# Moving two weight loads of an eight-core RWKV and expert layer ahead of a phase boundary, and adding drains behind TensorE groups

### What does this kernel compute?

```python
# _L0_attn_ref: an RWKV block
xn = _ln(x, ln1_g, ln1_b)
xp = _shift(xn)
k = (xn * mix_k + xp * (1.0 - mix_k)) @ Wk
v = (xn * mix_v + xp * (1.0 - mix_v)) @ Wv
r = jax.nn.sigmoid((xn * mix_r + xp * (1.0 - mix_r)) @ Wr)
wkv = _wkv(k, v, time_decay, time_first)          # a scan over the 2048 tokens
x = x + r * wkv @ Wo
yn = _ln(x, ln2_g, ln2_b)
yp = _shift(yn)
kk = jnp.square(jax.nn.relu((0.5 * yn + 0.5 * yp) @ Wfk))   # Wfk: 1024 x 4096
rr = jax.nn.sigmoid(yn @ Wfr)
return x + rr * (kk @ Wfv)                                   # Wfv: 4096 x 1024
# around it
x = _layernorm(x + _L0_attn_ref(x, ...))
x = _layernorm(x + _L0_ffn_ref(x, ...))   # 8 experts, 1024 x 1024, top 2 of 8,
                                          # all 8 computed and weighted
```

### What was edited?

Quarters 0 and 1 of Wfk are now issued by GpSimd after the mixes of the last chunk of phase 1 and ahead of that chunk's other GpSimd work; the issue waits until all K and V matmuls of that chunk are done. Behind the last Wfv matmul of each chunk of phase 2 (8 times) TensorE drains, and VectorE's evacuation waits for the drain. In phase 3 the same is done behind each expert pair and chunk (16 times).

```diff
     for c in range(NC1):
         l1_mixes(c)
+        if c == NC1 - 1:
+            pre01 = [(cKMM, 8 * NC1), (cVMM, 8 * NC1), (cMIXK, 8 * NC1),
+                     (cMIXV, 8 * NC1), (cMIXR, 8 * NC1), (cDX, 8 * NC1)]
+            for q in (0, 1):
+                P.op("gpsimd", lambda e, q=q: e.dma_start(
+                    Wfk_q[q][:], bass.AP(Wfk_h.tensor, q * D,
+                                         [[F, 128], [128 * F, NT], [1, D]])),
+                    waits=pre01, incs=[(cWFKQ[q], 16)], tag=f"wfkq{q}")
         l1_chunk(c)
...
-        for q in (0, 1):
-            P.op("gpsimd", lambda e, q=q: e.dma_start(
-                Wfk_q[q][:], bass.AP(Wfk_h.tensor, q * D,
-                                     [[F, 128], [128 * F, NT], [1, D]])),
-                waits=ph1_w, incs=[(cWFKQ[q], 16)], tag=f"wfkq{q}")
         for q in range(4):
             P.op("gpsimd", lambda e, q=q: e.dma_start(
                 Wfv_q[q][:], bass.AP(Wfv_h.tensor, q * 8 * 128 * D,
...
                         P.op("tensor", f_ffc, waits=(ff_w if i == 0 else []),
                              incs=([(cFFJ, 1)] if i == NT - 1 else []),
                              tag=f"ffc{c}_{i}")
+                    P.op("tensor", lambda e: e.drain(), incs=[(cFFD, 1)],
+                         tag=f"ffdr{c}")
...
-                         waits=[(cFFJ, 32 * (c + 1)), (cRR, 8 * (c + 1)),
+                         waits=[(cFFD, c + 1), (cRR, 8 * (c + 1)),
                                 (cX2E, max(0, 8 * c + i - 1))],
...
                             P.op("tensor", f_pmc,
                                  waits=(pm_w if i == 0 else []),
-                                 incs=([(cPMM, 1)] if i == NT - 1 else []),
                                  tag=f"pmmc{p}_{c3}_{i}")
...
                         P.op("tensor", f_bias,
                              waits=([(cRWT, 16), (cGB, cGB.n)] if i == 0
                                     else []),
-                             incs=([(cPMM, 1)] if i == NT - 1 else []),
                              tag=f"pbias{c3}_{i}")
+                P.op("tensor", lambda e: e.drain(), incs=[(cPMM, 1)],
+                     tag=f"pmdr{p}_{c3}")
```

### What does the profiler show before the change?

The page is one execution under the profiler, slowest core; times in us unless marked ns, Lnnn a source line. Parts: engine busy times, 40 slices in busy tenths (PEclk is TensorE's granted clock), DMA queues, the critical chain, the costliest instruction groups (busy, mean ns, idle before and its releaser), DMA issues.

```text
span 3380.4 us, 29539 instructions; the slowest of 8 cores (3356.9 to 3380.4 us)
## 1 busy us (share of the span) xinstructions
PE 1703.8 (50%) x9808; PEld 987.8 (29%) x9808; DVE 788.5 (23%) x1693; ACT 513.7 (15%) x1316; POOL 332.5 (10%) x599
## 2 busy tenths in 40 slices
PE   1444445445326454554545463614445778887733
PEld 0222223223114242333334242512223333333200
DVE  1444333444201111111101111001223222223133
ACT  0211222211211112121211111202210000000021
POOL 1222221221200100000000000011110000000000
PEclk9767676777659696978888797965556889998855
DMA  8200000000560000000000000041121142312011
GB/s 138 37 26 26 25 25 3 24 26 13 92 107 1 25 5 21 12 15 25 1 26 0 26 1 25 1 112 50 50 75 7 7 57 9 56 7 32 2 50 50
DMA packets 80678, 108.94 MB, mean 32 GB/s; under 512 B 9866, under 2 KB 46730, under 8 KB 80530
## 3 DMA queue, kind: packets, MB, share of 16 engines
q0 software_dynamic: 22000, 44.07, 8.3%
q1 hardware_dynamic: 58530, 62.98, 8.1%
HBM read 121.74 MB, written 25.17 MB: 43 GB/s over the span
## 4 chain that ended last, share of the span: by engine, by line
PE 43%; DVE 17%; ACT 11%; DMA 11%; issue 10%; POOL 2%; another core or an unknown queue 2%; ACTq 2%; DVEq 1%; SPq 0%; POOLq 0%
PE bk L618 11%; PE bk L1310 9%; PE bk L1000 8%; PE bk L1326 5%; DMA x_hbm<-x2cr 3%; ACT kk L979 3%; DMA xnew_hbm<-xnr 3%; PE bk L395 2%; PE bk L310 2%; DVE kk L985 2%; DMA xstg<-xT 2%; DVE ACC L1353 2%; PE bk L400 2%; PE bk L315 2%
## 5 line engine op out<-in xcount | busy, mean ns | idle before, releaser
L1000 PE MATMUL bk<-kk,Wfv_q 128*128 128x256 bf16 x1984 | 263.0, 276 | 281.1 <-DVE kk L985 281.1
L1310 PE MATMUL bk<-Zb,WexpR 128*128 128x512 bf16 x1280 | 313.7, 411 | 121.8 <-DVE Zb L1286 121.8
L1000 PEld LDWEIGHTS bk<-kk,Wfv_q 128*128 128x128 bf16 x1984 | 179.0, 98 | 365.2 <-issue 345.1
L985 DVE TENSOR_TENSOR kk<-kk 128x256 bf16<-128x256 bf16 x256 | 74.8, 292 | 854.5 <-ACT kk L979 854.5
L618 PE MATMUL bk<-ym,Wfk_q 128*128 128x256 bf16 x2048 | 273.3, 278 | 1.4 <-ACT rtmp L950 1.3
L1310 PEld LDWEIGHTS bk<-Zb,WexpR 128*128 128x128 bf16 x1280 | 132.4, 104 | 302.9 <-issue 175.5
L618 PEld LDWEIGHTS bk<-ym,Wfk_q 128*128 128x128 bf16 x2048 | 203.6, 100 | 30.2 <-issue 3.4
L979 ACT ACTIVATE kk<-bk 128x256 bf16<-128x256 f32 x256 | 98.2, 384 | 660.7 <-PE bk L618 660.7
L1353 DVE TENSOR_TENSOR ACC<-bk,ACC 128x512 f32<-128x512 f32 x128 | 78.0, 680 | 454.1 <-PE bk L1326 337.9
L1326 PE MATMUL bk<-Zb,WexpR 128*128 128x512 bf16 x768 | 167.7, 379 | 0.0
L618 PE MATMUL bk<-xm_k,Wk_sb 128*128 128x256 bf16 x512 | 77.3, 301 | 174.6 <-DVE xm_k L597 130.6
(11 more groups left out here) (131 smaller groups left out, 2245.7 us busy)
## 6 DMA issues: line engine op xcount, KB each, us to landing
WexpR<-WexpT POOLq DMA_DIRECT2D x8, 2048.0 KB, 21.8
Wfk_q<-Wfk POOLq DMA_DIRECT2D x4, 2048.0 KB, 57.0
x_c<-xT SPq DMA_DIRECT2D x8, 1024.0 KB, 6.7
xnew_hbm<-xnr SPq DMA_DIRECT2D x64, 128.0 KB, 1.8
xnin<-xnew_hbm SPq DMA_DIRECT2D x8, 1024.0 KB, 5.6
Wfv_q<-Wfv POOLq DMA_DIRECT2D x4, 2048.0 KB, 66.2
x_hbm<-x2cr SPq DMA_DIRECT2D x64, 128.0 KB, 1.8
x2in_oc<-x_hbm SPq DMA_DIRECT2D x4, 2048.0 KB, 8.9
```

Source lines behind the costliest of these rows:

```text
L985: lambda e, jj=jj: e.tensor_tensor(kk2[jj % 2][:, 0:C2], kk2[jj % 2][:, 0:C2], kk2[jj % 2][:, 0:C2], ALU.mult),
L1000: inst = e.matmul(bt[:, off:off + C2], Wfv_q[q][:, (j % 8) * D + i * 128: (j % 8) * D + i * 128 + 128], kk2[jj % 2][:, 0:C2], start=(jj == ...
L1310: inst = e.matmul(bk[i][:, 0:CM], wbuf[:, kt * D + i * 128: kt * D + i * 128 + 128], Zb[ei][:, kt * CM: kt * CM + CM], start=(ei == 0 and ...
```

### How long did it take before?

| what | value |
|---|---|
| time, median of 2 runs | 3409.31 us (3407.87 to 3410.75) |
| profiled execution, its own time | 3381.98 us |
| its span on the slowest core (core 5) | 3380.4 us |
| spans of the 8 cores | 3356.9 to 3380.4 us |
| mean granted TensorE clock, per core | 0.758 to 0.763 |
| busy TensorE matmul / VectorE / ScalarE / GpSimd | 50% / 23% / 15% / 10% |
| chain that ended last: TensorE / VectorE / ScalarE / DMA / issue | 43% / 17% / 11% / 11% / 10% |

### What did the forecast say?

The prediction took the core to be bound by weight loads at the boundary between phases 1 and 2. It summed 3409.3 - 29 (queue) + 2 (stores) + 2.5 (drains) = 3385 us, range 3368 to 3404.

### What happened to the run time?

Faster: a run takes 0.76% less time than it did.

The kernel with the change takes 3379.26 us (median of 32 runs, 3357.59 to 3416.86) against 3407.8 us (31 runs) for the kernel before. The ratio is 0.9924 with a 95% interval of 0.9904 to 0.9943: 26 us faster (19 to 33), 0.8%. The ratio leaves out executions in a slower state, in which the cores of a die show a lower clock, so it is not quite that of the two medians. The prediction was 3385 us.

What follows compares the result with a forecast made beforehand.

Steps and rivals of the forecast that it cites:

- What bounds the boundary: Between phases 1 and 2: TensorE waits for Wfr, last of seven loads of 14.4 us each; two fewer save 29 us.
- The early loads are through before the boundary: End of phase 1: two loads start at about 843 us, take 29 us, and end before the other five are issued.
- "I count nothing": Last chunk of phase 1: GpSimd's eight held-back wkv products, 0.7 us each, are done by about 852 us as before; no cost.
- 2 us for the stores that share the DMA engines with the loads: End of phase 1: early loads share the DMA engines with the first of eight stores, estimated to cost 2 us.
- 2.5 us for 24 drains: Phases 2 and 3: drains lie on the path ahead of the evacuation; 0.1 us each, 2.5 us allowed.
- The clock as the way to the other side: First chunk of phase 2: shorter rest loses full clock, adding 16 us; with costlier drains and stores 3414 us; no separate chance.

### Why was the prediction right?

The main cause of the measured 26 us (ratio 0.9924, 0.9904 to 0.9943) is the shorter queue of weight loads ahead of Wfr at the boundary between phases 1 and 2. With the change the first load issued at the boundary and Wfr's landing lie 69.2 us apart on the median core, against 96.6 us before, 27.4 us less. With the moved loads alone the kernel took 0.9869 (0.9794 to 0.9945) of the time before, and with the drains alone 1.0002 (0.9969 to 1.0034). With one of the two loads moved, the queue took 79.4 us, between the two. Of the 27.4 us some 4.4 us were lost again ahead of the boundary, where the stretch from the last Wv to the last Wo matmul took 40.6 us instead of 36.2 us; 22.8 us are left from the last Wv matmul to Wfr's landing.

**What bounds the boundary: right.** The prediction read that TensorE waits for Wfr behind six other loads, at 14.4 us each, and that two loads fewer bring 29 us. The row it used was that of core 5, which had the longest queue of the eight (100.8 us); on the median core it is 13.8 us a load, and 27.4 us.

**The early loads are through before the boundary: right.** The prediction had them through 29 us after their first issue. On the eight cores the second one landed 24 to 36 us after that issue, and 15 to 21 us ahead of the boundary's first issue. With the two loads left out altogether the queue at the boundary still took 67.4 us, so in the changed kernel nearly nothing of them is left in it.

**"I count nothing" for the wkv products that GpSimd holds back: this step failed, by 2.7 us.** The prediction let them catch up at 0.7 us each, as if VectorE went on undisturbed. On all eight cores the last product came 13.7 us behind the last Wv matmul, where it was 11.0 us. The held-back products ran back to back beside a scan of VectorE that took 3.07 instead of 0.75 us, and the chain of the last heads (exponential, scan, reciprocal, product) slid with it. When the loads were issued behind the products, the scans were at 0.75 us and the last product at 11.0 us again. Some 0.7 us were made good in the R matmuls that follow: the last of them came 21.1 us behind the last Wv matmul instead of 19.1 us.

**2 us for the stores that share the DMA engines with the loads: right on the median core, too small for the worst.** From the last R to the last Wo matmul it took 18.9 us against 17.0 us before, 1.9 us more, but 23.3 and 23.4 us on cores 6 and 7, where single stores took up to 6.6 us, and none took over 3.6 us before. The granted clock of TensorE was lower in this stretch too, but in the kernel without the two loads it was lower still (0.67 to 0.69 on six cores) and the stretch from the last Wv matmul on was no longer than before, 36.4 us. With the loads issued 12 us later, the stretch from the last Wv to the last Wo matmul took 47.6 us instead of 40.6 us, and a store up to 9.1 us. The Trainium skill, "DMA: Bandwidth & Descriptors", section "Issuing engines are not separate DMA queues", says that transfers issued from different engines run on the same 16 DMA engines and interleave. The stores are issued by SyncE and the loads by GpSimd, and these traces agree: single stores, 1.8 us as a rule, stretch to 6.6 and 9.1 us beside the loads.

**2.5 us for 24 drains: too much.** The prediction allowed 0.1 us for each. VectorE waited 1.40 us instead of 1.35 us ahead of the evacuation in phase 2, 0.4 us for eight drains, and 453.7 against 454.1 us in all in phase 3.

**The sum.** 3407.8 - 27.4 (queue) + 2.7 (products) - 0.7 (R) + 1.9 (stores) + 0.4 (drains) = 3385 us by medians over the cores of the profiled executions, against 3379.26 us measured. These steps are worth 23 us, and the 22.8 us read from the last Wv matmul to Wfr's landing say the same; that lies inside the measured gain of 19 to 33 us. Where the other few us of the 26 come from, if they are real, no trace shows. That the predicted 3385 us agrees with this sum to the us is luck, for single misses cancelled: 1.6 us too much for the queue, 2.7 us left out for GpSimd, 2 us too much for the drains.

**The clock as the way to the other side: it did not come.** The worry was that a shorter rest of TensorE would cost it the full clock in the first chunk of phase 2, 16 us; the 0.79 that it took for the clock there is in none of its rows. TensorE rested at a granted 0.50 (1.2 GHz) in both kernels, for 66.7 us before and 36.6 us with the change, and ran at 1.00 (2.4 GHz) in a like stretch of the first chunk in both. On most cores of both kernels it fell back to 0.50 once, for 3 to 10 us, in the first 26 us of the chunk. The first chunk took 109.9 us before and 109.1 us with the change from the first Wfr matmul to the first evacuation (median of eight cores), and phase 2 as a whole 1230.8 and 1229.0 us.

**Cores.** The profiled span of the slowest core moved by 6 us only, and a reader of these two numbers alone would have missed most of the gain. In this execution the cores 0 and 1 came to the last Wv matmul at 857 to 858 us, core 2 at 853, 6 and 7 at 845, and the others at 838 to 839, where all came at 838 to 842 us before. The code up to there is the same, and such cores turn up without the early loads too: with the drains alone core 4 came there at 852 us. So this is scatter of an execution; what sets it wasn't looked into. Times are compared over many runs, and traces from one mark to the next on the same core.

### What carries over to other kernels?

Where a phase opens on a load that stands last in a queue, each load that can be issued earlier takes its full time out of the queue, here 13.8 us, less what it costs where it goes instead, here 4.4 us for two. It can go as soon as the last reader of its memory is done, not when the phase is. Put it where the DMA engines idle and where no small store on the critical path will meet it: the same two loads 12 us later cost 7 us more in the stretch up to the last Wo matmul. A queue that issues in program order holds back its own engine's work too; look at what that work does to the neighbour when it comes in one burst.

### What was not expected of the hardware?

A scan of VectorE beside a burst of products on GpSimd can take several times as long, and by very different amounts: 0.75 us for the scan alone, 3.07 us where it started 0.42 us ahead of four products, and 0.84 us or 2.18 us, on different cores of one kernel, where it started 0.46 to 0.47 us behind the first of them. The scan that follows took 1.14 us in all these cases instead of 0.73 us. The lengths of the single products say which engine waited. Where the scan took 3.07 us, the first three products beside it took 0.73 to 0.76 us, hardly more than the 0.72 us of one alone, and only the fourth, beside the second scan, took 1.12 to 1.13 us; the scan was longer by 2.3 us, about three products. Where the scan took 0.84 us, the two products beside the scans took 1.12 and 1.10 us.

Why one scan is held for so much longer than another was not settled. Where it took 3.07 us, the second of the two load issues (846.26 to 848.09 us) was still running as the scan began at 847.67 us, and no run separates the issue and the loads' traffic from the burst of products. The 2.18 us came up beside products alone: there the one issue had ended half a microsecond before.

The Trainium skill, "SBUF — State Buffer", section "SBUF: two separate sides", states that VectorE and GpSimd share a pair of SBUF ports as an exclusive lock, for a VectorE operation with two inputs in SBUF against a GpSimd operation that reads SBUF, as here; whoever starts first keeps it for the whole instruction. That the two engines hold each other up agrees with this trace. That the one which started first isn't held does not show here: the scan that started 0.42 us ahead of four products ended at 850.74 us, they at 851.26 us. Spans on GpSimd are rough in this profile, so the order of the starts is less sure than the lengths of the scans.

A drain on TensorE behind a group of matmuls cost 0.05 us in phase 2 (11.2 against 10.8 us over eight), and nothing that shows in phase 3.
